# Norm roots and router exponentials by ScalarE, their offsets and the layer-scale products by VectorE, and a new order of the steps

### What does this kernel compute?

```python
def mlstm(q, k, v):                       # k = v = ctx
    ig, fg = x @ Wi + bi, x @ Wf + bf     # x = concat(q, k, v)
    log_D = masked(cumsum(log_sigmoid(fg)) differences) + ig
    D = exp(log_D - max_log_D)
    C = (q_h @ k_h.T) / sqrt(dh) * D
    h = C / (max(|C.sum(-1)|, exp(-max_log_D)) + EPS) @ v_h
    return (h - mean) * rsqrt(var + EPS) * ln_scale     # for each head

def ffn(x):
    w_topk, idx_topk = top_k(softmax(x @ W_r.T + b_r), 2)
    base1 = x @ W1.T + b1
    for k in range(2):
        oh = one_hot(idx_topk[:, k], E)
        h = gelu(base1 + (x @ A1 * oh) @ B1 * SCALING)
        y = h @ W2.T + b2 + ((h @ A2) * oh) @ B2 * SCALING
        res = res + w_topk[:, k:k + 1] * y
    return res

x = x + tanh(g_xattn) * mlstm(layernorm(x), ctx, ctx)
x = x + tanh(g_ffn) * ffn(layernorm(x))
```

### Which lines change?

ScalarE gets `rstd` of the second norm of pair 0 (logarithm, then exponential of minus one half), and `all_powers` and `ratio_powers` of pair 0. GpSimd keeps those of the first norm and of pair 1, and the head root of pair 1. The third step of every `rstd`, the offset, is VectorE's now. `scaled_sums`, four products of 128 x 512, goes from GpSimd to VectorE. Steps that ran in one block (normalizer, spread, the three parts of the split of the exponents, router, softmax, second lora, statistics) are cut into single steps, and the programs of all engines and the order of the loads and of the weights' splits are new. The router picks its two experts by ranks (how many logits are larger, or equal and earlier) in place of two rounds of maxima. The number of `warm` calls and their sizes stay; some stand elsewhere.

```diff
-        ORDER = ["up0a", "a1", "b2w", "up0b", "a2", "b1a", "up1a", "b1b", "down0a", "up1b", "down0b", "up2a", "up2b",
-                 "down1a", "down1b", "up3a", "up3b", "down2a", "down2b", "down3a", "down3b"]
-        assert sorted(ORDER) == sorted(PARTS)
+        ORDER = ["up0a", "b1a", "up0b", "a1", "a2", "down0b", "b1b", "up1b", "up1a", "down0a", "b2w", "up2b", "up2a",
+                 "down1a", "up3a", "down1b", "up3b", "down2a", "down2b", "down3a", "down3b"]
+        HIGH = ["up0a", "down0b", "up1a", "b1a", "up0b", "a1", "b1b", "down0a", "b2w", "a2", "up1b", "up2a",
+                "down1b", "up2b", "down1a", "up3a", "up3b", "down2b", "down2a", "down3b", "down3a"]
+        POOL_HIGH = []
...
+            tokens(0)
             tokens(1)
-            tokens(0)
             keys(0)
-            norm_scale()
             second_tokens()
             load("up0a")
+            load("down0b")
+            norm_scale()
+            keys(1)
+            load("up1b")
+            load("up1a")
+            load("b1w")
             load("small")
-            keys(1)
-            load("up1a")
             load("up0b")
-            load("up1b")
-            load("down0b")
-            load("b1w")
+            load("down0a")
+            load("up2a")
             small_biases()
-            load("down0a")
+            split("b1b")
+            load("down1a")
+            load("up3b")
+            load("down1b")
             keys_split()
             load("up3a")
             second_bias()
             load("up2b")
-            load("up3b")
-            split("b1b")
-            load("down1a")
-            load("up2a")
-            load("down1b")
             split("down1b")
             load("down2a")
             load("down2b")
...
-                pool.wait_ge(rs.sem, rs.at(n, 3 * b + 1))
+                pool.wait_ge(rs.sem, rs.at(n, 2 * b + 1))
                 tt(rv[:, which, 1, b:b + 1], rv[:, which, 0, b:b + 1], mhalf[:, 0:1], ALU.pow).then_inc(rs.sem, 1)
-                pool.wait_ge(rs.sem, rs.at(n, 3 * b + 2))
-                ts(rv[:, which, 2, b:b + 1], bn[:, which, b, 6:7], rv[:, which, 1, b:b + 1], -1.0, ALU.mult, ALU.mult)\
-                    .then_inc(rs.sem, 1)
 
...
-            def scaled_sums(m, b):
-                pool.wait_ge(av_s.sem, av_s.at(m, 2 * b + 2))
-                if m == 0:
-                    pool.wait_ge(ls_d.sem, 1)
-                else:
-                    pool.wait_ge(xo_d.sem, xo_d.at(m - 1, 3))
-                tt(heads(x1[:, b, :]), u[:, b * NH:(b + 1) * NH, 0:DH], heads(lnsg[:, :]), ALU.mult)\
-                    .then_inc(u_sc[b].sem, 1)
-
-
-            def powers(t):
-                pool.wait_ge(ro_d.sem, ro_d.at(t, 16))
-                tt(pe_[:, :], euler[:, :], ex[:, :], ALU.pow).then_inc(ro_e.sem, 1)
+            def all_powers(t):
+                pool.wait_ge(sm_d.sem, sm_d.at(t, 2))
+                if t > 0:
+                    pool.wait_ge(sm_t.sem, sm_t.at(t - 1, 1))
+                tt(pe_[:, 0:2 * NE], euler[:, 0:2 * NE], ex[:, 0:2 * NE], ALU.pow).then_inc(sm_a.sem, 1)
+
+            def ratio_powers(t):
+                pool.wait_ge(sm_d.sem, sm_d.at(t, 5))
+                if t > 0:
+                    pool.wait_ge(sm_t.sem, sm_t.at(t - 1, 4))
+                    pool.wait_ge(z_p.sem, z_p.at(t - 1, 2))
+                tt(pe_[:, 2 * NE:], euler[:, 2 * NE:], ex[:, 2 * NE:], ALU.pow).then_inc(sm_r.sem, 1)
 
             constants()
+            centring()
             rstd(0, 0, 0)
             rstd(0, 0, 1)
-            centring()
             rstd(1, 0, 0)
             rstd(1, 0, 1)
-            scaled_sums(0, 0)
-            scaled_sums(0, 1)
-            rstd(0, 1, 0)
-            rstd(0, 1, 1)
-            powers(0)
-            scaled_sums(1, 0)
             head_rstd(1, 0)
-            scaled_sums(1, 1)
+            head_rstd(1, 1)
             rstd(1, 1, 0)
-            head_rstd(1, 1)
             rstd(1, 1, 1)
-            powers(1)
+            all_powers(1)
+            ratio_powers(1)
...
+            def rstd(n, which, b):
+                ln, rs = ((ln1, rs1), (ln2, rs2))[which]
+                act.wait_ge(ln.sem, ln.at(n, 2 * b + 2))
+                act.activation(rv[:, which, 0, b:b + 1], bn[:, which, b, 7:8], ACT.Ln, bias=EPS_LN).then_inc(rs.sem, 1)
+                act.wait_ge(rs.sem, rs.at(n, 2 * b + 1))
+                act.activation(rv[:, which, 1, b:b + 1], rv[:, which, 0, b:b + 1], ACT.Exp, scale=-0.5)\
+                    .then_inc(rs.sem, 1)
+
+            def all_powers(t):
+                act.wait_ge(sm_d.sem, sm_d.at(t, 2))
+                act.activation(pe_[:, 0:2 * NE], ex[:, 0:2 * NE], ACT.Exp).then_inc(sm_a.sem, 1)
+
+            def ratio_powers(t):
+                act.wait_ge(sm_d.sem, sm_d.at(t, 5))
+                act.activation(pe_[:, 2 * NE:], ex[:, 2 * NE:], ACT.Exp).then_inc(sm_r.sem, 1)
+
...
             table("exp_and_others")
             gate_loads()
+            query_high(0, 0)
+            query_high(0, 1)
             key_high(0)
-            query_high(0, 0)
             tanh_gates()
-            query_high(0, 1)
-            value_high(0, 0)
-            value_high(0, 1)
             table("natural_log_exp_and_others")
             softplus(0)
+            value_high(0, 0)
             turned(0)
+            value_high(0, 1)
+            weights("up0a")
             query(1, 0)
-            weights("up0a")
+            weights("down0b")
             decay_exp(0, 0)
+            em_exp(0)
             decay_exp(0, 1)
+            c_high(0, 0)
             decay_exp(0, 2)
-            c_high(0, 0)
+            c_high(0, 1)
             decay_exp(0, 3)
-            c_high(0, 1)
-            weights("a1")
             decay_exp(0, 4)
+            c_high(0, 2)
+            query(1, 1)
             decay_exp(0, 5)
-            c_high(0, 2)
-            em_exp(0)
+            c_high(0, 3)
+            key_high(1)
             evacuate(0, 0)
-            c_high(0, 3)
             c_high(0, 4)
             c_high(0, 5)
             decay_exp(0, 6)
+            decay_exp(0, 7)
+            query_high(1, 0)
             evacuate(0, 1)
-            decay_exp(0, 7)
+            c_high(0, 6)
+            c_high(0, 7)
             squares(0, 0)
-            query(1, 1)
             evacuate(0, 2)
-            key_high(1)
-            c_high(0, 6)
-            query_high(1, 0)
-            c_high(0, 7)
-            head_rstd(0, 0)
             query_rest(1, 0)
             query_high(1, 1)
-            weights("b2w")
             evacuate(0, 3)
             squares(0, 1)
+            head_rstd(0, 0)
             query_rest(1, 1)
-            weights("up0b")
-            weights("a2")
-            head_rstd(0, 1)
-            normed(0, 0)
-            softplus(1)
+            weights("up1a")
             value_high(1, 0)
             weights("b1a")
-            weights("up1a")
+            head_rstd(0, 1)
+            weights("up0b")
+            weights("a1")
+            rstd(0, 1, 0)
+            softplus(1)
+            normed(0, 0)
+            rstd(0, 1, 1)
+            normed(0, 1)
+            x_high(0, 0)
             turned(1)
-            x_high(0, 0)
-            normed(0, 1)
-            value_high(1, 1)
             x_high(0, 1)
             x_rest(0)
             x_rest(1)
...
+            def scaled_sums(m, b):
+                dve.wait_ge(av_s.sem, av_s.at(m, 2 * b + 2))
+                if m == 0:
+                    dve.wait_ge(ls_d.sem, 1)
+                else:
+                    dve.wait_ge(xo_d.sem, xo_d.at(m - 1, 3))
+                tt(heads(x1[:, b, :]), u[:, b * NH:(b + 1) * NH, 0:DH], heads(lnsg[:, :]), ALU.mult)\
+                    .then_inc(u_sc[b].sem, 1)
 
...
+            def offset(n, which, b):
+                rs, of = ((rs1, of1), (rs2, of2))[which]
+                dve.wait_ge(rs.sem, rs.at(n, 2 * b + 2))
+                ts(rv[:, which, 2, b:b + 1], bn[:, which, b, 6:7], rv[:, which, 1, b:b + 1], -1.0, ALU.mult, ALU.mult)\
+                    .then_inc(of.sem, 1)
+
...
+            def ranks(n, step):
+                if step == 0:
+                    dve.wait_ge(ro_d.sem, ro_d.at(n, 1))
+                    tt(above, others(2), others(3), ALU.is_gt).then_inc(ro_d.sem, 1)
+                elif step == 1:
+                    tt(level, others(2), others(3), ALU.is_equal).then_inc(ro_d.sem, 1)
+                elif step == 2:
+                    dve.wait_ge(ro_d.sem, ro_d.at(n, 4))
+                    tt(level, level, earlier[:, :, :].unsqueeze(1).to_broadcast([P, 2, NE, NE]), ALU.mult)\
+                        .then_inc(ro_d.sem, 1)
+                elif step == 3:
+                    dve.wait_ge(ro_d.sem, ro_d.at(n, 5))
+                    tt(above, above, level, ALU.add).then_inc(ro_d.sem, 1)
+                else:
+                    dve.wait_ge(ro_d.sem, ro_d.at(n, 6))
+                    dve.tensor_reduce(rank[:, :, :], above, AX, ALU.add).then_inc(ro_d.sem, 1)
+
```

(322 more changed lines are left out.)

734 lines of the change are left out of this document (407 added, 327 removed).

### What does the profiler show before the change?

The page is one execution under the profiler, slowest core; times in us unless marked ns, Lnnn a source line. Parts: engine busy times, 40 slices in busy tenths (PEclk is TensorE's granted clock), DMA queues, the critical chain, the costliest instruction groups (busy, mean ns, idle before and its releaser), DMA issues.

```text
span 181.4 us, 4291 instructions; the slowest of 8 cores (177.9 to 181.4 us)
## 1 busy us (share of the span) xinstructions
PE 164.3 (91%) x1723; PEld 111.0 (61%) x1723; DVE 136.9 (75%) x292; ACT 107.8 (59%) x207; POOL 34.7 (19%) x62
## 2 busy tenths in 40 slices
PE   1769999867799999999999999999999999999982
PEld 0236457545468787767767756967577577575540
DVE  1485969999999999999899997795566445255463
ACT  2054449999789988678485689247351514356210
POOL 4350340204206000030708621250000000000000
PEclk9995589969999999999999999999999999999999
DMA  5999971039000280000050600000002000000002
GB/s 167 270 351 292 340 225 71 0 52 323 34 0 4 34 316 5 0 5 0 18 217 0 235 2 0 4 2 0 0 4 116 0 4 0 0 4 0 0 0 116
DMA packets 4611, 14.55 MB, mean 80 GB/s; under 512 B 752, under 2 KB 880, under 8 KB 4464
## 3 DMA queue, kind: packets, MB, share of 16 engines
q1 hardware_dynamic: 4448, 14.06, 23.9%
q10 hardware_dynamic: 144, 0.23, 0.4%
HBM read 13.24 MB, written 1.05 MB: 79 GB/s over the span
## 4 chain that ended last, share of the span: by engine, by line
PE 65%; DVE 14%; ACT 8%; issue 5%; POOL 3%; DMA 3%; DVEq 1%; SPq 0%; ACTq 0%
PE hid L1275 26%; PE y L1275 23%; PE u_lora L1275 8%; PE ring L1275 4%; DMA xin<-in_x 3%; PE gates_av L1275 3%; DVE w_l L1025 2%; POOL rv L377 1%; DVE bn L870 1%; ACT hid L434 1%; ACT C_h L492 1%; ACT w_h L499 1%; DVE x L856 1%; DVE gvs L796 1%; DVE x L851 1%
## 5 line engine op out<-in xcount | busy, mean ns | idle before, releaser
L1275 PE MATMUL y<-w_h,gvs 128*128 128x512 f16 x128 | 42.4, 379 | 0.0
L434 ACT ACTIVATE hid<-hid,b1s 128x256 f32<-128x256 f32 x64 | 26.6, 471 | 26.0 <-PE hid L1275 13.8
L1275 PE MATMUL hid<-xT_h,w_h 128*128 128x256 f16 x128 | 34.9, 273 | 0.0
L1275 PE MATMUL hid<-xT_h,w_l 128*128 128x256 f16 x128 | 34.9, 273 | 0.0
L1275 PE MATMUL hid<-xT_l,w_h 128*128 128x256 f16 x128 | 34.9, 273 | 0.0
L1275 PE MATMUL u_lora<-a,gvs 128*128 128x128 f16 (+1 forms) x256 | 32.6, 206 | 0.0
L1275 PEld LDWEIGHTS u_lora<-a,gvs 128*128 128x128 f16 x256 | 19.4, 98 | 10.3 <-issue 1.9
L1275 PE MATMUL y<-w_l,gvs 128*128 128x512 f16 x64 | 24.3, 379 | 0.0
L790 DVE TENSOR_TENSOR gvs<-hid,gvs 128x512 f16<-128x512 f32 x16 | 11.0, 690 | 13.2 <-ACT gvs L457 13.1
L1275 PEld LDWEIGHTS y<-w_h,gvs 128*128 128x128 f16 x128 | 12.5, 98 | 11.3
L1275 PE MATMUL u_lora<-identh 128*128 128x512 f16 x39 | 14.5, 517 | 4.0 <-DVE minus L1048 4.0
(11 more groups left out here) (222 smaller groups left out, 357.0 us busy)
## 6 DMA issues: line engine op xcount, KB each, us to landing
stage<-in_w2t SPq DMA_DIRECT2D x4, 512.0 KB, 4.7
kvin<-in_ctx_T SPq DMA_DIRECT2D x2, 512.0 KB, 5.9
hid<-in_w1t SPq DMA_DIRECT2D x2, 512.0 KB, 8.3
gvs<-in_w1t SPq DMA_DIRECT2D x2, 512.0 KB, 8.7
stage<-in_b1lo SPq DMA_DIRECT2D x1, 1024.0 KB, 12.5
kvin<-in_w1t SPq DMA_DIRECT2D x2, 512.0 KB, 6.5
kvin<-in_w2t SPq DMA_DIRECT2D x2, 512.0 KB, 3.8
xoo<-in_small SPq DMA_DIRECT2D x1, 912.0 KB, 11.3
```

Source lines behind the costliest of these rows:

```text
L434: act.activation(hid[:, int(second), i % 2, k * T:(k + 1) * T], H[i % 2][:, k * T:(k + 1) * T], ACT.Gelu_apprx_tanh, bias=b1s[:, 2 * i + k ...
L1275: return pe.matmul(out_, l, r, start=start, stop=stop, skip_group_check=True)
```

### How long did it take before?

| | |
|---|---|
| median of two runs | 182.82 us (182.04 to 183.6) |
| the profiled execution | 183.1 us, span of its slowest core 181.4 us |
| spans of the cores | 177.9 to 181.4 us |
| TensorE (PE) | 164.3 us busy, 91% |
| VectorE (DVE) | 136.9 us, 75% |
| ScalarE (ACT) | 107.8 us, 59% |
| GpSimd (POOL) | 34.7 us, 19% |

### What was predicted before the run?

TensorE was taken to bound the back, VectorE as second limit, with the gain in the first 50 us. 2.0 us less in front and about 0.3 us less behind took 182.8 us to 180.5 us, between 176.5 and 184.5.

### Did it help?

The edit saved 2.0% of the run time.

| | kernel before | changed kernel |
|---|---|---|
| median, timed beside each other | 182.61 us (10 runs) | 179.3 us (11 runs, 178.49 to 179.97) |
| ratio | | 0.9802, 95% interval 0.9764 to 0.9839 |
| span of the profiled execution, slowest core | 181.4 us | 177.6 us |
| span of its fastest core | 177.9 us | 173.7 us |
| GpSimd busy | 34.7 us | 20.3 us |

The account below looks back on a forecast made before the run.

Parts of the forecast that it names:

- Nearly no slack in the back: Back of the kernel: TensorE is busy all the time from 70 to 110 us, so only about 0.3 us less.
- VectorE pays for the products: First 50 us: VectorE takes two layer-scale products, some 0.65 us each against 1.24 us on GpSimd, partly on path: plus 0.6 us.
- The strongest way to the other side: VectorE, 95 to 99% busy from 30 to 110 us, gets 3 us more; if all on the chain, about 187 us.
- The root to ScalarE: First 50 us: second norm's root leaves GpSimd, 1.3 us on the chain becomes about 0.7, so 0.6 us saved.
- the ratio and router: Before the first layer flows: 3.5 us GpSimd power becomes a short exponential, router steps are interleaved: perhaps 0.8 us saved.
- The gates ahead of centring: First 50 us: gates' products move ahead of centring products, 1.4 us of TensorE's time before softplus, scan and decay: perhaps 1.2 us saved.

### Why was the prediction right, and which of its terms were not?

I forecast 180.5 us, 1.3% less, from 176.5 to 184.5; it was 179.3 us, 2.0% less. The direction was right, and most of the gain lies in front, as forecast. Several terms were not right, and that their sum came out near is in part luck: one had the wrong sign, one stands for a wait that was not there, and two gains were missing.

**Main cause.** The gain comes from engines and order together, and from neither alone, where order means all the rest of the change (steps, loads, splits, unread matmuls, the router by ranks, the offsets). With the new order but the four products, the roots and the exponentials of pair 0 back on GpSimd, the kernel was 1.9% slower than before (1.0188); with the old order and the new engines, at plain places, it was 4.3% slower (1.0425); with both 2.0% faster. Within the new order, putting only the products back cost 2.4 us, and only the roots and exponentials 6.0 us. As the chains of waits read, the new order puts short steps of VectorE and ScalarE close behind each other, and that pays only if nothing in them waits for GpSimd, or is held by it. Which part of the new order the gain needs was not tried.

**Nearly no slack in the back (forecast 0.3 us): mis-sized.** From the first scores of pair 1 to the end the kernel took 120.5 us before and 119.4 us after, 1.1 us less. With the products back on GpSimd it took 120.3 us, so the products' move makes most of that. With them back the chain of waits ran through VectorE again from 88 to 100 us; without them it is matmuls. The share of TensorE on the chain of waits rose from 65 to 80%.

**VectorE pays for the products, plus 0.6 us: the wrong sign.** The products take 0.68 us each on VectorE and 1.24 us on GpSimd. Counted as added load they should have cost; moved back to GpSimd they cost 2.4 us. Part of this is the time of GpSimd's product itself, part the small VectorE steps that are held beside it: 0.94 to 1.20 us in place of 0.16 to 0.18 us, four times. A third part is the clock: from 34 to 50 us it was 0.82 to 0.93 with the products on GpSimd, and 1.00 on half the cores without. How the 2.4 us divide was not measured.

**The strongest way to the other side, VectorE's load on the chain, 187 us: refuted.** With the four products taken off VectorE again the kernel was slower, not faster. VectorE's busy time fell from 136.9 to 135.4 us though it got 2.7 us of products, and its share of the chain fell from 14 to 6%.

**The root to ScalarE, 0.6 us, and the ratio and router, 0.8 us: about right in sum, wrong as a picture.** From the first decays to the first transposed x of pair 0 the fastest core took 22.2 us before and 21.7 us after, with eight more unread matmuls in it; from there to the first scores of pair 1, 14.6 and 13.9 us. That is 0.5 and 0.7 us, near the two terms. But I took them as savings of single steps. In the new order with those steps on GpSimd the same two stages on the slowest core took 23.9 and 18.0 us, against 23.1 and 13.9 us: two roots stood on the chain, VectorE stood for 2.4 us behind a power of 2.92 us with the masked rows behind it in its queue, and at a lower clock two groups of matmuls took 1.4 us more. The move is worth 6.0 us there, because the steps behind it wait in order.

**The gates ahead of centring, 1.2 us: a wait that was not there.** The centring products take about 1.1 us, not 1.4, and in the kernel before they were not what the gates' products waited for. The chain reaches these through VectorE's split of the gate weights, on the slowest core as here and on core 7 alike:

```profile
12.97 0.34 DVE wg_l L1063
...
13.36 1.42 PE gates_av L1275 x48
```

In the changed kernel the gates' products start behind eight unread matmuls (3.4 us, from 11.4 to 14.8 us on the slowest core). From first statistics to first decays the cores at full clock took 14.1 to 14.9 us before and 14.2 to 16.1 us after, though fewer matmuls stand ahead of the decays now. No gain of the swap is seen.

**The order of the loads: missing from the sum.** The first statistics begin at 5.7 to 7.2 us before (mean 6.4) and at 4.3 to 7.2 us after (mean 5.3), and on the fastest core this is 1.4 of the 4.2 us. On the slowest core of the changed kernel they began at 6.8 us, so there it gave nothing. That the loads' order does it is likely, and was not tried alone.

**The clock of the opening: missing from the sum.** I saw a reduced clock before 50 us and gave it no term. In the kernel before, three cores ran all or part of 14 to 24 us at 1.2 GHz after eight unread matmuls at 4 to 8 us and a thinner stretch behind them; the opening of such a core took 17.7 us in place of 14.7. What sets these cores apart is open: core 1, which fell, was busy 2.17 of the 4 us from 8 to 12 us and 1.71 of the next 2; core 3, which did not, 2.18 and 0.53. By the mean clock of the slowest core, a third of the executions were set by such a core, and took some 1.6 us longer. In the changed kernel TensorE begins at 6.9 to 9.8 us in place of 4.0, and no core fell to half speed before 34 us. Putting twelve unread matmuls back at the front of the changed kernel brought half speed back and cost 4.9% (1.0283 against 0.9802). But moving them alone in the old order made it 1.5% slower, so this too belongs to the order as a whole. As an average over executions the opening's clock is an estimated 0.5 us of the 3.3 (a third of 1.6 us).

### What carries over to other kernels?

When engines and order change together, cost the order by what each engine's queue holds behind a slow step: a reduction that waits for a GpSimd power holds everything written behind it, needed or not. Before work moves between GpSimd and VectorE, look in the trace for small VectorE steps that take as long as the GpSimd step beside them; then less work on GpSimd can be worth more than less work on VectorE. And look at the granted clock behind an added wait: with the root and the exponentials back on GpSimd, two groups of matmuls took 3.16 us in place of 1.72. And in a program on eight cores read the granted clock of every core, since the time is the slowest one's.

### What did the hardware show that I had not expected?

- A VectorE step on 128 x 16 with two SBUF operands took 0.94 to 1.20 us beside a GpSimd product of 128 x 512, against 0.16 us alone (the run with the products back on GpSimd); in the kernel before, batch statistics beside such a product took their usual 0.70 us.
- In the same run two GpSimd products in the back took 4.39 us together by the profile, two in the front 1.18 and 1.19 us each.
- A GpSimd offset of 128 x 1 took 1.85 us beside a VectorE split of 128 x 1024 and ended with it (the old order with the new engines); it took 0.27 us in the kernel before.
- The same program fell to half clock on some cores and not on others in one execution, and, with the unread matmuls in front, stayed there from 18 to about 40 us on two cores.
